# The order of transposes, rotary pieces and value pieces in the opening of an eight-core attention and expert layer

**Profiler page.** How to read it: one execution, slowest core, us unless ns; L and a number is a source line. 1 busy time by engine, 2 the same in 40 slices (tenths; PEclk the granted TensorE clock), 3 DMA queues, 4 the chain that set the end, 5 groups by cost and what they waited for, 6 DMA issues and landing times.

```text
span 2914.6 us, 69430 instructions; the slowest of 8 cores (2853.4 to 2914.6 us)
## 1 busy us (share of the span) xinstructions
PE 2525.4 (87%) x24086; PEld 1525.9 (52%) x24118; DVE 1429.3 (49%) x2616; ACT 1777.5 (61%) x2686; POOL 422.9 (15%) x521
## 2 busy tenths in 40 slices
PE   3577798999999999999999999888889898898881
PEld 1343344444434334333333332378888798888881
DVE  4456565755446544344433321355554565555655
ACT  2355545887767787776888889644444454454541
POOL 1111111111011000002100010022113121231213
PEclk9798899999999999999999999989999999999995
DMA  7566744556444446334433359409797897988959
GB/s 166 117 174 173 207 157 153 170 161 227 124 145 150 152 140 202 116 104 132 118 99 105 99 119 196 113 30 168 132 179 127 141 173 130 181 134 143 181 133 314
DMA packets 251261, 436.06 MB, mean 150 GB/s; under 512 B 26150, under 2 KB 147110, under 8 KB 250928
## 3 DMA queue, kind: packets, MB, share of 16 engines
q0 software_dynamic: 149648, 200.84, 36.3%
q1 hardware_dynamic: 101280, 230.79, 26.7%
HBM read 449.82 MB, written 116.39 MB: 194 GB/s over the span
## 4 chain that ended last, share of the span: by engine, by line
PE 68%; DMA 13%; issue 6%; ACT 6%; DVE 5%; SPq 1%; another core or an unknown queue 1%; POOL 1%; DVEq 0%; ACTq 0%; POOLq 0%
PE pAV L977 16%; PE pS L956 11%; PE PJ L919 8%; PE pS L1051 8%; PE PJ L927 8%; DMA w_sb<-w 6%; PE pS L1065 4%; PE pAV L1051 4%; ACT probs L1148 3%; PE pAV L1065 3%; DMA xs<-xt 2%; PE PJ L987 2%; PE PJ L1030 2%; PE PJ L1075 1%; DVE st L1225 1%
## 5 line engine op out<-in xcount | busy, mean ns | idle before, releaser
L1148 ACT ACTIVATE probs<-pS 128x1024 bf16<-128x1024 f32 (+3 forms) x1280 | 1071.8, 906 | 302.4 <-PE pS L956 294.1
L977 PE MATMUL pAV<-probs,vr 128*128 128x512 bf16 (+3 forms) x2560 | 675.2, 351 | 12.7 <-DVE probs L1281 10.5
L956 PE MATMUL pS<-qT,kr 64*128 64x512 bf16 (+3 forms) x2560 | 455.7, 353 | 19.2 <-ACT probs L1148 17.3
L1051 PE MATMUL pS<-xT,w_sb 128*128 128x0 bf16 x5632 | 363.9, 221 | 33.6 <-issue 23.3
L956 PEld LDWEIGHTS pS<-qT,kr 64*128 64x128 bf16 x2560 | 132.7, 93 | 486.3 <-issue 474.6
L1245 DVE TENSOR_TENSOR tt<-PJ,tab 128x1024 bf16<-128x1024 f32 x160 | 194.9, 1219 | 335.0 <-PE PJ L919 324.0
L1051 PEld LDWEIGHTS pS<-xT,w_sb 128*128 128x128 bf16 x5632 | 329.2, 98 | 42.4 <-issue 39.0
L1179 ACT ACTIVATE su<-pS 128x512 bf16<-128x512 f32 x330 | 197.0, 597 | 179.5 <-PE pS L1051 162.3
L919 PE MATMUL PJ<-xnT,wk_sb 128*128 128x512 bf16 x1024 | 255.7, 396 | 55.2 <-DVE xto L1263 30.3
L977 PEld LDWEIGHTS pAV<-probs,vr 128*128 128x128 bf16 x2560 | 172.3, 98 | 243.0 <-issue 190.2
L1464 DVE TENSOR_TENSOR hT<-su,pS 128x512 bf16<-128x512 bf16 x330 | 226.6, 687 | 146.4 <-ACT su L1179 141.7
(11 more groups left out here) (153 smaller groups left out, 2398.7 us busy)
## 6 DMA issues: line engine op xcount, KB each, us to landing
w_sb<-w POOLq DMA_DIRECT2D x64, 1024.0 KB, 27.6
vr<-v_scr SPq DMA_DIRECT2D x160, 384.0 KB, 4.6
kr<-k_scr SPq DMA_DIRECT2D x160, 256.0 KB, 3.7
xs<-xt SPq DMA_DIRECT2D x64, 512.0 KB, 5.0
w_sb<-w POOLq DMA_DIRECT2D x16, 2048.0 KB, 50.7
y_scr<-ysb SPq DMA_DIRECT2D x128, 256.0 KB, 7.4
v_scr<-vext POOLq DMA_DIRECT2D x64, 384.0 KB, 3.8
k_scr<-kab POOLq DMA_DIRECT2D x64, 256.0 KB, 3.1
```

What stands on the lines that cost most here:

```text
L956: m = pe.matmul(pS[n % 2][:, hh, off:512], kr[c % NKV][hs, ks], qt[hs, pr % 2, off:512])
L977: m = pe.matmul(pAV[:, hh, off:512], vr[c % NKV][:, s % 8, 64 * hh:64 * hh + 128], probs[n % 4][:, hh, off:512], start=False, stop=(s == 1 ...
L1051: m = pe.matmul(pUV[slot][:, x, :].shape_from_register(sr[gg]), w[:, kc, 128 * fc:128 * (fc + 1)], xT[:, kc, 512 * gg:512 * (gg + 1)].shap ...
L1148: a_.activation(probs[n % 4][:, :, off:512], pS[n % 2][:, :, off:512], AF.Exp, scale=SCALE).then_inc(S["a_e"], 1)
```

**Starting point.**

- profiled execution: 2916.1 us
- its span, slowest core (of 2853.4 to 2914.6): 2914.6 us
- PE busy: 2525.4 us (87%)
- ACT busy: 1777.5 us (61%)
- DVE busy: 1429.3 us (49%)
- POOL busy: 422.9 us (15%)
- DMA moved: 436.06 MB, 150 GB/s
- 0 to 20 us: PE busy, DMA share: 1.60 us, 0.88
- 40 to 60 us: PE, DVE, ACT busy, PE clock: 7.44, 11.98, 5.46 us, 0.75
- 60 to 80 us: the same: 11.19, 11.99, 5.72 us, 0.76
- 120 to 140 us: the same: 9.02, 7.61, 7.55 us, 0.66
- 140 to 160 us: the same: 18.58, 9.52, 12.39 us, 1.00

**Computes.**

```
x = x + attention(layernorm(x))     # 2 x 8192 x 1024, 16 heads of 64
x = x + experts(layernorm(x))       # 8 experts, the best 2 for each row
# attention:
q, k, v = x @ Wq, x @ Wk, x @ Wv
q, k = rope(q), rope(k)             # rotary positions
# scores masked by pages of 16, 8 latent keys and values added, softmax, @ v, @ W_out
```

**Change tried.** The four transposes of the next group are emitted one by one between the pieces of the current group: T, R, T, V, T, R, T, V, where before came T, T, T, T, R, R, V, V. The first group's transposes stand ahead of the loop. The table of a group is loaded one group earlier, and the loads of keys and values into attention's buffers are looked for after each piece.

```diff
     yield ("PW", 0)
+    yield ("TB", 0)
+    for b in range(4):
+        yield from item(("T", b))
+    yield ("LK",) + pj.one()
     for uu in range(5):
-        yield ("TB", uu)
-        for b in range(4):
-            yield from item(("T", 4 * uu + b))
-        if uu == 0:
-            yield ("LK",) + pj.one()
+        if uu < 4:
+            yield ("TB", uu + 1)
         if uu == 2:
             yield ("C2",)
         if uu == 3:
             yield ("PW", 1)
-        for a in range(2):
-            yield from item(("R", 0, 0, uu, a))
+        jobs = [("R", 0, 0, uu, 0), ("R", 0, 0, uu, 1)]
         if uu:
-            for a in range(2):
-                yield from item(("V", 0, 0, uu - 1, a))
-            yield from kv()
+            jobs = [jobs[0], ("V", 0, 0, uu - 1, 0), jobs[1], ("V", 0, 0, uu - 1, 1)]
+        for x in range(4):
+            if uu < 4:
+                yield from item(("T", 4 * uu + 4 + x))
+            if x < len(jobs):
+                yield from item(jobs[x])
+                yield from kv()
     yield from item(("LAT", 0, 0))
```

**Estimate beforehand.** In the opening no engine is full; TensorE waits on a chain through VectorE, ScalarE and itself. Losses of 5 us (groups 1 to 3) and 2 us (first group) against savings of 4.62 and about 3 us gain about 1: 2917 us, range 2900 to 2934.

**After the run.** The edit cost 0.55% of the run time.

The changed kernel takes 2926.5 us (median of 22 runs, 2915.2 to 3027.4) where the kernel before takes 2911.4 us (22 runs, 2901.1 to 3143.9): ratio 1.0055 with a 95% interval of 1.0032 to 1.0078, that is 16 us slower (9 to 23). Medians include a few disturbed executions, ratios leave them out.

What follows compares the result with a forecast made beforehand.

Steps and rivals of the forecast that it cites:

- The mechanism of the wait: Opening: both rotary pieces of a group wait for the copy of a fresh transpose, where before only the first did.
- rotary step: Opening: 4.42 us of chain, 3.41 us for eight matmuls after a pause, 1.23 us of table product; 9.06 us.
- value step: Opening: the value piece hides under one tile's normalizing, 3.23 us; two of these and two rotary steps give 24.6 us.
- I take 5 us more: Opening, groups 1 to 3: taken from a span of 10 us more to 1 us less.
- the prediction's fast case: Opening: TensorE keeps the rate of the second eight matmuls, 1.62 us, so a group takes 21.0 us.
- The saved table wait: Opening, group 3: its table leaves a group earlier, so the 4.62 us TensorE lost to it go.
- The last group: End of the opening: no transposes before it, so it starts about 3 us sooner than 133.34 us.
- The strongest way against the forecast: Opening: every rotary piece starts after a pause at the slow rate; opening ends about 8 us later, time 2926 us.

**Why the prediction was wrong.**

The main cause: in the changed order the second rotary piece of each group also waits for the copy of transposes issued just ahead of it, whose data it does not need, and TensorE runs the piece behind that pause at half its rate. The copy stands behind the statistics and the deviation of a later tile. The piece waits 2.84 us and then takes 3.57 us, where 1.89 is the full rate; the opening grew by 9.9 us, from 144.5 to 154.4. With this one wait lifted it took 136.0 us. With the wait kept and TensorE's pauses filled by extra matmuls it took 148.9 us, and a group that had none but fast pieces 22.3 us, no more than before the change (22.4). So either one removed brings a group back to its old length; what the two take off the opening overlaps and does not add up. The time over that of the kernel before went from 1.0055 (1.0032 to 1.0078) to 1.0003 in both cases (0.9968 to 1.0037 and 0.9966 to 1.0039); these intervals touch the first one, and only that of the kernel with all rotary pieces freed, 0.9995 (0.9969 to 1.0022), lies clear of it.

- **The forecast** was 2917 us, no change to speak of (1 us gained), with a range of 2900 to 2934 us. The time is within the range and within 2%, but the kernel is 16 us (9 to 23) slower, so the direction was wrong.
- **The mechanism of the wait was foreseen.** The prediction priced a rotary step (chain, eight matmuls, table product) at 9.06 us if TensorE starts slow, a value step at 3.23 us, 24.6 us a group. Measured: 9.14 and 3.22 us for a first pair, and groups of 25.4 us. The sum left out the two combining operations behind each second table product: the second rotary step took 10.07 us.
- **The step that failed is the size of that term.** Between 10 us more at the slow rate and 1 us less at the fast one over three groups, the prediction took the middle: "I take 5 us more". No middle occurred: all seven rotary pieces of groups 0 to 3 that waited for a copy took 3.22 to 3.57 us on the slowest core, after pauses of 2.51 to 11.99 us on TensorE; only the first of group 4, after 2.38 us, took 1.89. Groups 1 and 2 alone lost 6.9 us, and group 0, priced at 2 us, lost 3.7. With TensorE's pauses filled by extra matmuls, the wait of 2.84 us stayed, the pieces took 1.89 us and a group 22.3 us, near the 21.0 us of the prediction's fast case. This pair of prices was sound; the choice between them was not.
- TensorE's granted clock was 0.50 while a piece of 3.57 us ran (116.48 to 119.90 us) and 1.00 while one of 1.89 us ran with the pauses filled (110.80 to 112.60 us): its two levels, 1.2 and 2.4 GHz. The Trainium skill, "TensorE: Matmul & The Clock Gate", section "What's actually happening", says that the throttled state is the default and that activity releases it; these runs agree.
- **The saved table wait was given back.** The prediction counted 4.6 us for the table of group 3, and it was there: loading the tables earlier, alone, took 6.7 us off the opening of the kernel before. But in the changed kernel VectorE waited 9.06 us in the same group for rows that load beside the second weights, where it had waited 0.99 us for them (their load took 12.12 us, and 4.05 before), and the group took 30.3 us in place of 30.1. With those weights loaded two groups earlier the wait was 0.29 us and the group 22.5 us. This term was missing from the sum.
- **The last group** was to start 3 us sooner for want of transposes; it is 2.4 us shorter. Not priced at all: the first rotary matmul comes 1.5 us later, at 40.0 us. It waits for a load of weights in both kernels, and no run shows why that lands later.
- **In the prediction's own terms** the opening was to be 0.6 us shorter (7 us lost, 7.6 saved) and was 9.9 us longer. Of these 10.5 us, about 5.3 are groups 0 to 2 at the slow rate, 3.2 the rows in group 3, 1.5 the later first matmul and 0.6 the last group.
- **The strongest way against the forecast** was named as every rotary piece starting at the slow rate, with an opening 8 us longer and 2926 us. In groups 0 to 3 that is what happened, and it should have been the likeliest case. That 2926.5 us was measured is luck: the terms of the prediction give 4.4 us for this case and not 8 (12 lost, 7.6 saved), and 2926 was counted from the 2918.3 us of three runs, where 22 runs of the kernel before gave 2911.4.

What stays open: the opening's 9.9 us are fewer than the 16 us (9 to 23) of the time, and with all rotary pieces freed of the wait for fresh copies the opening was 13 us shorter than before the change, but the time only 1 us (9 faster to 6 slower). Of those 13 us the earlier tables alone give 6.7. The profiled executions point past attention: the first matmul of the experts starts at 1859.7 us before the change (median of the 8 cores), 1863.9 in the changed kernel, and 1849.6 with all rotary pieces freed, so 10 of the 13 us are still there. The experts behind it take 1005 to 1057 us on the cores before and 992 to 1063 in the changed kernel, and the slowest core sets the time. These are single executions; no run tests what the experts do with the gain.

**What to carry to other kernels.**

When work is interleaved, look at what each wait counts: a semaphore value taken from "the last one issued" binds a piece to whatever now stands just ahead of it, though its data were ready long before. Where a sum has a slow and a fast price for matmuls behind a wait, settle from the trace which pause each will have, and do not average: here the one case that came about cost 10.6 us over three groups where the average had 5.3. And when one load is moved out of the way, look for the next one behind it: here rows that load beside weights.

**What the runs showed of the hardware.**

After a pause of 2.84 us, in a cycle where TensorE also runs transposes and a value piece, the next eight matmuls of 512 columns took 3.57 us at a granted clock of 0.50; with extra matmuls that left 1.11 us of the pause they took 1.89 at 1.00. The windows of 40 to 100 us (stretch, length, busy us of TensorE's matmuls and its weight loads, VectorE, ScalarE and GpSimd, each with its instructions, granted clock, DMA share, GB/s) of the changed kernel and of the one with the pauses filled:

```profile
40.00:100.00 60.00, 29.43 (x165) 15.91 (x166) 28.28 (x47) 14.09 (x33) 4.13 (x6) 0.74 0.37 103
```

```profile
40.00:100.00 60.00, 41.45 (x230) 21.49 (x231) 29.35 (x49) 15.62 (x36) 4.12 (x6) 0.83 0.37 103
```

Matmuls whose results nobody reads thus made the opening 5.5 us shorter. The mean clock of that stretch was 0.75 before the change, and 0.74 with it, so the mean does not tell these two kernels apart. A load of 512 KB of rows took 12.12 us from issue to landing beside 1.5 MB of weights, and 3.35 us with those loaded earlier. Also unexpected: an opening 13 us shorter is not 13 us of time.
